# First context load moved to ScalarE's queue, gate loads moved behind the second context, ScalarE's first operations reordered

## The edit

The two halves of the first context are issued from ScalarE's queue, and the two gate loads go to SyncE's queue behind the second context. ScalarE's first activation is now a Tanh of a column of ones (`load_tables`). Its list up to `exp(1)` is in another order: `c_hi(0)` comes after the operands of the first scores, and the masks, `cT_hi(1, 1)`, `tanh_gates` and `c_hi(1)` change places.

```diff
+        table_probe = sb("table_probe", [P, 1], F32)
...
             load_x(0)
-            load_c(0, slice(0, MT // 2))
-            load_c(0, slice(MT // 2, MT))
             load_x(1)
             load_c(1)
+            sp.dma_start(gates[:, 0:1], g_xattn.partition_broadcast(P)).then_inc(g_in, 16)
+            sp.dma_start(gates[:, 1:2], g_ffn.partition_broadcast(P)).then_inc(g_in, 16)
             sp.dma_start(mask_sb[:, :], ...
...
+            def load_first_ctx(half):
+                tiles = slice(half * MT // 2, (half + 1) * MT // 2)
+                act.dma_start(c_sb[:, 0, tiles, :],
+                              ctx_in[0].rearrange("(p j) d -> p j d", j=MT)[:, tiles, :]).then_inc(
+                                  (c_in_half, c_in[0])[half], 16)
+
+            def load_tables():
+                act.wait_ge(ones_ok, 1)
+                act.activation(table_probe[:, :], ones[:, 0:1], ACT.Tanh)
...
-            act.dma_start(gates[:, 0:1], g_xattn.partition_broadcast(P)).then_inc(g_in, 16)
-            act.dma_start(gates[:, 1:2], g_ffn.partition_broadcast(P)).then_inc(g_in, 16)
-
-            tanh_gates()
-            split_c_hi(0)
+            load_first_ctx(0)
+            load_first_ctx(1)
+            load_tables()
             split_cT_hi(0, 0)
             split_cT_hi(0, 1)
             split_xsT_hi(0)
+            split_c_hi(0)
+            mask_to_bias(0)
+            split_cT_hi(1, 0)
+            split_cT_hi(1, 1)
+            tanh_gates()
             split_c_hi(1)
-            split_cT_hi(1, 0)
-            mask_to_bias(0)
+            exp(0)
             mask_to_bias(1)
-            split_cT_hi(1, 1)
             mask_to_bias(2)
-            exp(0)
             split_xsT_hi(1)
             exp(1)
             split_ET_hi(0)
```

More of the change, by code:

```diff
@@ L262, in load_c @@
                 sp.dma_start(c_sb[:, b, tiles, :],
-                             ctx_in[b].rearrange("(p j) d -> p j d", j=MT)[:, tiles, :]).then_inc(
-                                 c_in[b] if tiles.stop == MT else c_in_half, 16)
+                             ctx_in[b].rearrange("(p j) d -> p j d", j=MT)[:, tiles, :]).then_inc(c_in[b], 16)
             load_x(0)
-            load_c(0, slice(0, MT // 2))
-            load_c(0, slice(MT // 2, MT))
             load_x(1)
             load_c(1)
+            sp.dma_start(gates[:, 0:1], g_xattn.partition_broadcast(P)).then_inc(g_in, 16)
+            sp.dma_start(gates[:, 1:2], g_ffn.partition_broadcast(P)).then_inc(g_in, 16)
             sp.dma_start(mask_sb[:, :], mask.rearrange("b m -> (b m)").partition_broadcast(P)).then_inc(mask_in, 16)
```

## The computation

```python
def xattn(xn, c, mask):                       # xn = layernorm(x)
    scores = einsum('bsd,bmd->bsm', xn, c) / sqrt(D)
    scores = where(mask[:, None, :], scores, -1e30)
    return einsum('bsm,bmd->bsd', softmax(scores), c)

def bitlinear(x, w):                          # x to 8 bits by row, w to {-1, 0, 1} * mean|w|
    return einsum('bsd,hd->bsh', activation_quant(x), weight_quant(w))

x = x + tanh(g_xattn) * xattn(layernorm(x), ctx, mask)
x = x + tanh(g_ffn) * bitlinear(gelu(bitlinear(layernorm(x), w1)), w2)
```

## The kernel as it stood

| what | value |
|---|---|
| time, 3 runs | median 66.52 us (66.2 to 67.04) |
| span of the profiled execution | 64.7 us |
| busy share of the span | PE 86%, PEld 67%, DVE 81%, ACT 78%, POOL 70% |
| granted TensorE clock, all 40 slices | 9 tenths or more |
| chain that ended last, by engine | PE 43%, ACT 25%, DVE 11%, DMA 8%, issue 7% |
| DMA, issue to landing (median) | c_sb halves of 256 KB 4.9 us; x_sb 7.0 us; gates 3.7 and 4.9 us |
| first VectorE work on x0 | starts at 4.26 us |
| TensorE's first wait on c_sb ends | 6.03 us (first half), 6.79 us (second half) |

### One profiled run, no edit

How to read it: one execution, slowest core, us unless ns; L and a number is a source line. 1 busy time by engine, 2 the same in 40 slices (tenths; PEclk the granted TensorE clock), 3 DMA queues, 4 the chain that set the end, 5 groups by cost and what they waited for, 6 DMA issues and landing times.

```text
span 64.7 us, 1260 instructions
## 1 busy us (share of the span) xinstructions
PE 55.8 (86%) x382; PEld 43.2 (67%) x384; DVE 52.3 (81%) x141; ACT 50.4 (78%) x75; POOL 45.0 (70%) x89
## 2 busy tenths in 40 slices
PE   2982769889999999999999999999894699989930
PEld 1312568568699998889999898873432557769810
DVE  3033796899995999999998799979899999998440
ACT  0701899999999699789964368998999999999400
POOL 4005198898808699899269988795989999994000
PEclk9999999999999999999999999999999999999999
DMA  0389999999910000000000000000000001022442
GB/s 0 129 166 349 410 374 359 394 408 407 369 41 0 0 15 0 0 0 0 0 5 0 0 10 5 0 0 0 0 0 0 0 22 60 10 81 81 162 162 81
DMA packets 4198, 6.63 MB, mean 103 GB/s; under 512 B 608, under 2 KB 2656, under 8 KB 4192
## 3 DMA queue, kind: packets, MB, share of 16 engines
q1 hardware_dynamic: 3904, 6.55, 28.5%
q10 hardware_dynamic: 288, 0.00, 0.2%
HBM read 5.51 MB, written 1.05 MB: 101 GB/s over the span
## 4 chain that ended last, share of the span: by engine, by line
PE 43%; ACT 25%; DVE 11%; DMA 8%; issue 7%; SPq 1%; ACTq 0%
ACT h L524 9%; DMA c_sb<-in_ctx_dram 8%; PE psum L968 7%; PE psum L907 6%; PE psum L901 5%; PE psum L895 5%; PE psum L886 4%; ACT q2T L531 4%; ACT c_hi L469 3%; PE psum L865 3%; ACT cT_hi L461 3%; PE psum L950 3%; ACT mask_bias L474 2%; PE psum L872 2%; PE psum L879 2%
## 5 line engine op out<-in xcount | busy, mean ns | idle before, releaser
L311 POOL TENSOR_TENSOR c_lo<-c_sb,c_hi 128x1024 fp32r<-128x1024 f32 x4 | 9.6, 2396 | 3.3 <-ACT c_hi L469 3.3
L702 DVE TENSOR_REDUCE absmax<-h 128x1 f32<-128x1024 f32 x8 | 9.5, 1205 | 0.1
L524 ACT ACTIVATE h<-psum,descale 128x1024 f32<-128x1024 f32 x8 | 8.8, 1118 | 0.3 <-PE psum L950 0.3
L968 PE MATMUL psum<-w2T,q2T 128*128 128x256 bf16 x64 | 8.0, 272 | 0.8 <-ACT q2T L531 0.7
L950 PE MATMUL psum<-w1T,q1T 128*128 128x512 bf16 x30 | 7.8, 380 | 0.4 <-ACT h L524 0.2
L375 POOL TENSOR_SCALAR q<-h,qscale 128x1024 int8<-128x1024 f32 x7 | 7.8, 1124 | 0.2
L531 ACT ACTIVATE q2T<-psum 128x1024 bf16<-128x1024 int8 x8 | 7.8, 1049 | 0.0
L968 PEld LDWEIGHTS psum<-w2T,q2T 128*128 128x128 bf16 x64 | 6.0, 97 | 2.2 <-ACT q2T L531 1.3
L484 ACT ACTIVATE E<-E,neg_max 128x512 f32<-128x512 f32 x8 | 5.8, 725 | 1.5 <-DVE neg_max L623 1.5
L491 ACT ACTIVATE ET_hi<-psum 128x512 fp32r<-128x512 f32 x8 | 4.8, 601 | 2.5 <-PE psum L886 2.5
L635 DVE TENSOR_TENSOR cT_lo<-psum,cT_hi 128x512 fp32r<-128x512 f32 x8 | 5.4, 685 | 0.5 <-ACT cT_hi L461 0.5
(11 more groups left out here) (83 smaller groups left out, 144.6 us busy)
## 6 DMA issues: line engine op xcount, KB each, us to landing
w_sb<-in_L_ffn_w_dram SPq DMA_DIRECT2D x2, 1024.0 KB, 9.8
c_sb<-in_ctx_dram SPq DMA_DIRECT2D x3, 512.0 KB, 8.7
x_sb<-in_x_dram SPq DMA_DIRECT2D x4, 256.0 KB, 7.0
out_dram<-x1c SPq DMA_DIRECT2D x8, 128.0 KB, 1.7
c_sb<-in_ctx_dram SPq DMA_DIRECT2D x2, 256.0 KB, 4.9
mask_sb<-in_mask_BxS_bk_dram SPq DMA_DIRECT2D x1, 256.0 KB, 6.3
gates<-in_g_xattn_dram ACTq DMA_DIRECT2D x1, 0.5 KB, 3.7
gates<-in_g_ffn_dram ACTq DMA_DIRECT2D x1, 0.5 KB, 4.9
```

The lines of the kernel that those rows point to most:

```text
L311: pool.tensor_tensor(c_lo[:, b % 2, :, :], c_sb[:, b, :, :], c_hi[:, b % 2, :, :].bitcast(F32), ALU.subtract).then_inc(c_lo_ok, 1)
L524: act.activation(h[:, t % HBUF, :], psum[:, n:n + 2, :].rearrange("p a n -> p (a n)"), ACT.Gelu, scale=descale1[:, t:t + 1]).then_inc(gelu ...
L702: dve.tensor_reduce(absmax2[:, t:t + 1], h[:, t % HBUF, :], AX.X, ALU.max, apply_absolute_value=True).then_inc(absmax2_ok, 1)
L968: last = pe.matmul(psum[:, FFN_BANK[t], 0:D], q2T[:, t % HBUF, j * P:(j + 1) * P], w2T[:, j, :], start=(j == 0), stop=(j == HT - 1))
```

## On the chip

The kernel now needs 3.8% more time.

| kernel | median, us | lowest to highest | runs |
|---|---|---|---|
| before | 66.44 | 66.2 to 67.04 | 4 |
| changed | 69.09 | 68.64 to 69.6 | 4 |

The changed kernel takes 1.0378 of the time of before, 95% interval 1.0329 to 1.0427: slower by 2.6 us. The profiled execution has a span of 67.2 us in a device time of 69.01 us. The granted clock is the share of its full speed that TensorE was allowed. Its mean is 0.971 to 0.974 in all four executions of the changed kernel; on the page of the kernel before it is 9 tenths or more in every slice. The ratios leave out executions that lie more than 1.5% above the fastest of the same kernel, so in some experiments they are not quite the ratio of the medians.

The account below looks back on a forecast made before the run. The prediction took context landing, then ScalarE's queue and a GpSimd side chain, to bound the first 14 us, and TensorE 14 to 30 us. 66.5 + 1.9, less about 0.4, gave 68.0 us, range 66.8 to 69.1.

Parts of the forecast that it names:

- The chain through GpSimd: Late c_hi(0) delays c_lo(0), rstd, the second batch's xs and xsT_hi(1) without slack; batch 1's scores start 1.2 to 2.0 us later.
- Its size: On ScalarE, c_hi(0) ends near 9.7 us, 1.9 us later than before, behind two cT_hi and xsT_hi(0).
- The step that failed: On TensorE, a late start of batch 1's scores moves the end by nearly its whole size; 1.9 us in the sum.
- The side: Whole kernel: slower by over 2%, chance 0.58; within 2%, 0.34; faster by over 2%, 0.08.
- the 0.4 us taken off: After the late start, small waits close up on the way, giving back about 0.4 us.
- The rest of ScalarE's new order: Two mask conversions leave the way to the first exp; worth little, as ScalarE still does them before the second exp.
- The strongest way to the other side: Earlier context: c_hi(0) ends only about 0.7 us later, VectorE and ScalarE catch up; near 66.7 us; within 2%, chance 0.34.

## Afterwards

### Why the prediction of 68.0 us had the right side and came out 1.1 us low

**The main cause of the measured 2.6 us is the place of the rounding of the first context, `c_hi(0)`, in ScalarE's list: it holds GpSimd's list, TensorE then idles 1.7 us, and its clock halves for 3.4 us.** About half of the loss, 1.26 us, is the late start, and the other half, 1.3 us, is the clock. With `c_hi(0)` put back alone the kernel took 1.0088 of the time before, and with only this operation moved in the kernel before it took 1.047, more than with the whole change (1.0378).

**The chain through GpSimd was right.** The prediction was that a late `c_hi(0)` delays `c_lo(0)`, the variance and the normalised rows of the second batch by as much, with no slack, and so the scores. The delay was 1.26 us at `c_hi(0)`, 1.27 at the normalised rows, 1.25 at their rounding, 1.26 at the scores. So was the step that TensorE, busy in a fixed order, passes a late start on to the end in full: with the clock held, 1.26 us of loss were left. With GpSimd normalising those rows before `c_lo(0)`, and `c_hi(0)` still late, the kernel took 1.0113 of before.

**Its size was set too high.** The prediction put `c_hi(0)` 1.9 us later and used this as the delay of the scores. It reckoned that the context, issued about 0.45 us earlier, would gain little, that x would land a little later, and that the first rounding of x, `xsT_hi(0)`, could hardly start before 8.2 us. That rounding started at 7.54. In fact the second half of the context let TensorE go on at 5.85 us instead of 6.79, and VectorE started on x at 4.08 instead of 4.26. Issued beside x, the first context came 0.9 us earlier, and x no later. Without that help the delay is larger: with `c_hi(0)` alone moved, GpSimd started to normalise the rows at 13.89 us instead of 11.71, 2.2 us later.

**The step that failed: what TensorE does with the gap.** The prediction took the late start as the whole price and even took off 0.4 us for waits that would close up. Nothing closed up, and the gap had a price of its own. TensorE idled from 11.85 to 13.58 us, did only transposes up to 15.10, with 0.21 us of idle time among them, and idled 0.30 us again; then the granted clock stood at 0.50 from about 15.6 to 19.0 us, which is the 1.2 GHz level instead of 2.4. The four matmuls of the second batch's scores took 1.88 us instead of 1.16, eight transposes 1.70 instead of 0.88. Seven matmuls of zeros in the gap, with the scores starting no earlier, held the clock at 1.00 in every execution and gave 67.78 us: 1.3 of the 2.6 us are the half clock. The Trainium skill says in "TensorE: Matmul & The Clock Gate", Part 1 (the HAM clock gate), that "the default state is throttled, and activity releases the throttle". The trace agrees: the clock fell after idle time, to 0.50 at about 15.6 us, and was back at 1.00 at about 19.0 us, while TensorE was working without a pause.

**The side was in part luck.** The terms missed in both directions: the delay was 0.6 us too long, the 0.4 us taken off did not come, and the 1.3 us of the clock were not in the sum. Together that is about the 1.1 us by which 68.0 is low, and 69.09 lies at the very top of the range of 66.8 to 69.1. With the clock held the kernel took 1.0195 of the time before (1.0174 to 1.0216), which can't be told from the 2% line. What put it clearly beyond 2% was the half clock, a cost that the prediction did not have.

**The rest of ScalarE's new order was taken as a small gain, and was none.** The prediction said that two mask conversions leaving the way to the first exp were worth little. Once `c_hi(0)` was put back, they and the other new places in the list (the first mask's and that of the second context's rounding among them) cost about half a microsecond. With `c_hi(0)` put back, ScalarE stood 1.82 us waiting for the mask to land, work that filled this time before stood behind it, and the two masks still lay ahead of the second batch's rounding, which started at 14.47 us; executions at full clock took 66.87 to 67.37 us. With these, too, as before, the kernel took 66.56 us. In the changed kernel itself this cost did not show at that start: there ScalarE waited 0.41 us for TensorE's transposes, which waited for GpSimd, before that rounding. So it should not add to the 1.26 and 1.3 us but remain when the larger cost is taken away; this is read from the trace, as the moved loads were not tried with `c_hi(0)` alone late.

**The strongest way to the other side did not come.** It was that the context would land so much earlier that the delay was 0.7 us and the others caught up, near 66.7 us. The landing did come 0.9 us earlier, but the delay was 1.26 us, and TensorE, which is busy nearly throughout from 16 us on, in a fixed order, caught up almost nothing: the gap to before was 2.62 us at 23 us and 2.54 at the end.

The costs in steps, each from a run, and in this order only: loads alone 66.56 us (no change); with the new places of masks and `c_hi(1)` about 67.05 (median of the four executions at full clock); with `c_hi(0)` late too, but the gap filled, 67.78; without the filler 69.09. How the half microsecond splits between masks and `c_hi(1)` was not tried.

### What to carry to other kernels

Before an operation is moved back in one engine's list, look for what a third engine makes from its result: the price here came back through GpSimd, not through the scores that the new order served. A gap ahead of dense TensorE work is to be priced twice, once as the late start and once as the stretch at half clock that may follow; if it can't be closed, matmuls whose result nobody reads can fill it, as seven did here. And a load that lands earlier is worth only what the next load's landing allows: here the scores started 0.55 us early and TensorE then waited 0.70 us for the third context.

### What the runs showed of the hardware that was not expected

- A wait of 1.73 us on TensorE, followed by 1.5 us of transposes, was followed by a fall to half clock. The mean clock of all four executions (0.971 to 0.974) fits one such fall in each, as 3.4 us at half clock in a span of 67.2 make 0.975. In the trace the fall came some 2 us after the wait had ended, in the middle of other work: the cause stands well ahead of its effect.
- Where the idle time was broken up (1.20 and 0.85 us, with transposes between), as with `c_hi(0)` put back alone, the kernel kept the full clock in four executions of six and lost it in two, which took 68.59 and 69.19 us against 66.87 to 67.37. With GpSimd's list reordered (0.94 and 0.85 us) it lost it in one of four, and the kernel before, with waits of 0.2 us in its profile, in one of nine (68.84 us against 66.39 to 66.65). A median over such runs hides two kinds of execution. Why one execution falls and another does not is open.
- Two queues that load at once gave the first context 0.9 us earlier, of which 0.44 us is the earlier issue (0.72 instead of 1.16 us). TensorE's wait for its second half ends at 5.77 to 6.02 us in the five traces with the moved load, at 6.79 and 6.99 in the two without. The three later contexts took 10.4 to 10.7 us (median) from issue to landing instead of 8.5 and 8.7, in part because they were issued earlier (the second at 1.62 instead of 2.57 us). The Trainium skill says in "DMA: Bandwidth & Descriptors", section "Issuing engines are not separate DMA queues", that issuing from several engines saves only the time on the issuing sequencer. For the kernel as a whole this case agrees: the loads alone made 1.0008 of the time before. For the landing of this one load it does not, as the 0.9 us are more than the 0.44 us saved at the issue.
